# Small levels of a triangular inverse kept as compact 32x32 blocks, and merged with block-diagonal 128x128 weights

**Profiler page.** One profiled execution on the slowest core, in us unless ns is written; L12 is line 12 of the kernel. 1 busy time (PEld: TensorE's weight loads), 2 busy tenths in 40 slices (PEclk: granted clock), 3 DMA queues, 4 the chain that ended last, 5 costly groups with the idle time before them and its releaser, 6 DMA issues. The chain is left out here.

```text
span 1166.8 us, 24888 instructions; the slowest of 8 cores (1138.3 to 1166.8 us)
## 1 busy us (share of the span) xinstructions
PE 1007.7 (86%) x9900; PEld 730.9 (63%) x9914; DVE 668.2 (57%) x1553; ACT 464.5 (40%) x1347; POOL 331.0 (28%) x169
## 2 busy tenths in 40 slices
PE   5777889877998888997688799985999899998998
PEld 3266776666866667666587655553556466666665
DVE  3868777776677766878564232266774333334433
ACT  3534635445445345453453221114773334333111
POOL 2564351644425433436434100044600000000000
PEclk9888999988899889998998799996888799997999
DMA  4361220512214222202320302313720004000431
GB/s 120 120 197 63 97 96 14 166 45 93 67 62 131 70 84 74 73 19 73 106 80 1 108 28 82 98 37 109 219 72 1 0 1 151 1 1 1 115 108 55
DMA packets 56066, 88.54 MB, mean 76 GB/s; under 512 B 6192, under 2 KB 25104, under 8 KB 55952
## 3 DMA queue, kind: packets, MB, share of 16 engines
q1 hardware_dynamic: 55680, 86.69, 23.5%
q10 hardware_dynamic: 272, 0.26, 0.1%
HBM read 82.74 MB, written 4.19 MB: 75 GB/s over the span
## 5 line engine op out<-in xcount | busy, mean ns | idle before, releaser
L621 POOL TENSOR_TENSOR KQ<-KT,dec 128x2048 f32<-128x2048 f32 x28 | 132.2, 4720 | 128.2 <-PE bankQ L818 110.8
L752 ACT ACTIVATE R<-ktm 32x128 f32<-32x128 f32 x320 | 98.2, 307 | 154.4 <-DVE ktm L1287 151.4
L818 PE MATMUL bankQ<-KQ 128*128 128x128 f32 x896 | 138.9, 303 | 5.4 <-issue 5.1
L818 PEld LDWEIGHTS bankQ<-KQ 128*128 128x128 f32 x896 | 122.6, 210 | 15.8 <-issue 12.2
L818 PE MATMUL bankP<-XT,W 128*128 128x512 f32 x192 | 99.6, 644 | 20.5 <-DVEq L1111 18.5
L1244 DVE TENSOR_TENSOR Bl<-bankQ,mask 128x256 f32<-128x256 f32 x112 | 46.8, 418 | 58.5 <-PE bankQ L818 56.6
L1595 PE MATMUL e_bank_d<-e_dn,e_hT 128*128 128x256 f32 (+1 forms) x288 | 77.1, 398 | 0.0
L818 PE MATMUL bankD<-Ysb,R 128*32 128x32 f32 (+2 forms) x2304 | 63.3, 210 | 13.5 <-issue 13.5
L1646 DVE TENSOR_TENSOR e_hT<-e_sg,e_bank_u 128x512 f32<-128x512 f32 (+2 forms) x54 | 27.2, 507 | 82.4 <-PE e_bank_u L1581 68.6
L818 PEld LDWEIGHTS bankP<-XT,W 128*128 128x128 f32 x192 | 35.2, 203 | 57.4 <-issue 27.7
L818 PE MATMUL bankY<-ktm,Bl 128*32 128x32 f32 x2560 | 40.9, 204 | 31.4 <-DVE Aqk L1245 19.4
(11 more groups left out here) (286 smaller groups left out, 2147.0 us busy)
## 6 DMA issues: line engine op xcount, KB each, us to landing
dec<-decay SPq DMA_DIRECT2D x144, 256.0 KB
e_gu<-in_L_ffn_gate_up SPq DMA_DIRECT2D x18, 368.0 KB, 3.1
e_gu<-in_L_ffn_gate_up SPq DMA_DIRECT2D x9, 512.0 KB, 3.4
e_dn<-in_L_ffn_down SPq DMA_DIRECT2D x36, 128.0 KB, 3.3
l_W<-in_L_ffn_kv_wT SPq DMA_DIRECT2D x8, 512.0 KB, 9.2
decay<-KQ SPq DMA_DIRECT2D x9, 256.0 KB, 2.0
W<-in_L_attn_Wv SPq DMA_DIRECT2D x4, 512.0 KB, 4.4
W<-in_L_attn_Wk SPq DMA_DIRECT2D x4, 512.0 KB, 5.4
```

The costliest lines, as they stand in the source:

```text
L621: nc.gpsimd.tensor_tensor(KQ[k % 2][:, 0, :], KT[:, :], d, ALU.mult).then_inc(scaled, 1)
L752: last = nc.scalar.activation(out[near(j), :, near(j)], source[near(j), :, :], ACT.Copy)
L818: return nc.tensor.matmul(out, lhsT, rhs, start=first, stop=last)
```

**Timings so far.**

- time, median of 3 runs: 1161.26 us
- profiled execution, span of the slowest core: 1166.8 us (the other cores 1138.3 to 1166.7)
- PE, matmuls: 1007.7 us busy, 86%
- PEld, weight loads: 730.9 us, 63%
- DVE (VectorE): 668.2 us, 57%
- ACT (ScalarE): 464.5 us, 40%
- POOL (GpSimd): 331.0 us, 28%
- pair products, `bankQ<-KQ`, x896: 138.9 us, 303 ns each
- DVE keeps their parts, `Bl` and `Aqk`, x112 each: 46.8 and 57.1 us, 418 and 510 ns each
- 32-row merges, `bankY<-ktm,Bl` x2560 and `bankD<-Ysb,R` x2304: 40.9 and 63.3 us
- ACT spreads R to the diagonal, x320: 98.2 us, 307 ns each
- POOL scales keys by decay, x28: 132.2 us, 4720 ns each

**Computes.**

```python
q = short_conv(x @ Wq, conv_q); k = short_conv(x @ Wk, conv_k); v = short_conv(x @ Wv, conv_v)
q = l2norm(q) * DK ** -0.5
k = l2norm(k)                                  # 16 heads, DK = DV = 128, T = 512
g = -exp(A_log) * softplus(x @ Wf1 @ Wf2 + dt_bias)     # decay, by groups of 16 channels
beta = sigmoid(x @ Wb)
def step(S, (qt, kt, vt, gt, bt)):
    S = S * exp(gt)
    S = S + kt * (bt * (vt - kt @ S))
    return S, qt @ S
y = rmsnorm(o * silu(x @ Wg + bg)) * norm_w @ Wo
```

**Patch.** Levels 0 to 4 work on all 16 cells at once. Pair products, B, T, R, Y and the query part are held compact, [128, 16, 32], four 32-row blocks on top of each other. Pair products use 32 columns of weights and 32 moving columns a block. Before each merge ScalarE copies B, and after it R, to the diagonal of a cleared 128x128 operand, and one matmul a cell merges its four blocks. Levels 5 and 6 become products of the 32 and 64 rows that take part, their transposes are computed as products and not by a transpose, and ScalarE moves their results. The norms' small arithmetic moves from VectorE to GpSimd, silu of the gates moves ahead of the levels, `ktm` is copied by ScalarE, the first two decay products of a group start in the chunk recurrence of the one before, and the bookkeeping of PSUM banks is rewritten (`Units`). New tiles are cleared once by VectorE; R is cleared by GpSimd in later groups. The core of the diff:

```diff
-        Bl = sb("Bl", [P, LEVELS, 2, 4, P])
-        Tm = sb("Tm", [P, CELLS, P])
+        KQP = KQ[1]
...
-        Ysb = sb("Ysb", [P, 2, 4, HALF])
+        Bc = [sb(f"Bc{l}", [P, CELLS, NEAR]) for l in range(SMALL)]
+        Bd = [sb(f"Bd{j}", [P, CELLS, P]) for j in range(2)]
+        Aqc = sb("Aqc", [P, CELLS, NEAR])
+        Tc = sb("Tc", [P, CELLS, NEAR])
+        Rc = sb("Rc", [P, CELLS, NEAR])
+        Ysb = sb("Ysb", [P, CELLS, NEAR])
+        B5 = sb("B5", [P, CELLS, NEAR])
+        BY = sb("BY", [P, CELLS, HALF])
+        Tm = sb("Tm", [P, CELLS, HALF])
         R = sb("R", [P, CELLS, P])
...
+            def norms(which, grp):
+                pool.wait_ge(squared, 2 * SLOTS * grp + SLOTS * (which + 1))
+                v = slice(which * CELLS, (which + 1) * CELLS)
+                then(nc.gpsimd.tensor_scalar(ss[:, v], sq[:, v], 1e-6, None, ALU.add))
+                then(nc.gpsimd.tensor_tensor(rr[:, v], ss[:, v], mhalf[:, :], ALU.pow))
+                if which == 0:
+                    bt = flat(beta[:, SLOTS * grp:SLOTS * (grp + 1), :])
+                    if grp == 0:
+                        pool.wait_ge(d_act, 5)
+                    then(nc.gpsimd.tensor_tensor(brk[:, :], rr[:, v], bt, ALU.mult))
+                    nc.gpsimd.tensor_tensor(cc[:, :], brk[:, :], rr[:, v], ALU.mult).then_inc(norm_ready, 1)
+                else:
+                    then(nc.gpsimd.tensor_scalar(rq[:, :], rr[:, v], float(DH) ** -0.5, None, ALU.mult))
+                    then(nc.gpsimd.tensor_scalar(rq2[:, :], rq[:, :], 1.0 / DH, None, ALU.mult))
+                    nc.gpsimd.tensor_tensor(rq2[:, :], rq2[:, :], rq[:, :], ALU.mult).then_inc(norm_ready, 1)
+            def scale_y(c, grp):
...
+                def spread_b(l):
+                    k = SMALL * grp + l
+                    act.wait_ge(b_ready, k + 1)
+                    if k >= 2:
+                        act.wait_ge(*YU.full(("a", *divmod(k - 2, SMALL))))
+                    for j in range(NEARS):
+                        last = nc.scalar.activation(Bd[k % 2][near(j), :, near(j)], Bc[l][near(j), :, :], ACT.Copy)
+                    last.then_inc(Bd_spread, 1)
+                def spread_r(l):
+                    s = 1 << l
+                    act.wait_ge(R_ready, SMALL * grp + l + 1)
+                    if grp and l == 0:
+                        act.wait_ge(R_cleared, grp)
+                    for j in range(NEARS):
+                        to, of = R[near(j), :, near(j)], Rc[near(j), :, :]
+                        if l:
+                            to, of = upper(to, s), upper(of, s)
+                        last = nc.scalar.activation(to, of, ACT.Copy)
+                    last.then_inc(R_spread, 1)
...
+                for b in range(TPB):
+                    silu_gates(b)
+                spread_b(0)
+                spread_b(1)
+                for l in range(SMALL - 1):
+                    spread_r(l)
+                    if more and l >= 2:
+                        if l == 2:
...
+                def pairs(l):
+                    x = ("pairs", grp, l)
+                    s = 1 << l
+                    pe.wait_ge(scaled, NL * grp + l + 1)
+                    pe.wait_ge(q_scaled, LEVELS * grp + l + 1)
+                    pe.wait_ge(*QU.free(x))
+                    for t in range(CELLS):
+                        for j in range(NEARS):
+                            out = QU.tile(x)[near(j), t * NEAR:(t + 1) * NEAR]
+                            kq = KQ[l % 2][:, :, tokens(t, j)]
+                            last = mm(out.rearrange("p (w n s) -> p w n s", w=2, s=s), kq[:, 0, :],
+                                      kq.rearrange("p w (n two s) -> p w n two s", two=2, s=s)[:, :, :, 1, :])
+                    last.then_inc(Q_written, 1)
...
+                def merge_a(l):
+                    x = ("a", grp, l)
+                    pe.wait_ge(Bd_spread, SMALL * grp + l + 1)
+                    if l:
+                        pe.wait_ge(T_ready, SMALL * grp + l)
+                    pe.wait_ge(*YU.free(x))
+                    for t in range(CELLS):
+                        last = mm(bankY[:, t * NEAR:(t + 1) * NEAR], Bd[(SMALL * grp + l) % 2][:, t, :],
+                                  Tc[:, t, :] if l else near_eye[:, :])
+                    last.then_inc(Y_written, 1)
+                def merge_b(l):
+                    pe.wait_ge(y_ready, (SMALL + 1) * grp + l + 1)
+                    pe.wait_ge(R_spread, SMALL * grp + l)
+                    pe.wait_ge(*DU.free(("t", grp, l)))
+                    for t in range(CELLS):
+                        last = mm(bankD[:, t * NEAR:(t + 1) * NEAR], R[:, t, :], Ysb[:, t, :])
+                    last.then_inc(D_written, 1)
...
+                for l in range(SMALL):
+                    merge_a(l)
+                    if l < 2:
+                        turn_values(2 * l)
+                        turn_values(2 * l + 1)
+                    elif more:
+                        if l == 2:
+                            pe.wait_ge(w_loaded, 48 * (grp + 2))
+                        project(l - 2, grp + 1)
+                    if l:
+                        merge_b(l)
+                    if l + 2 < SMALL:
+                        pairs(l + 2)
+                    elif l + 2 == SMALL:
+                        near_pairs(0)
+                        near_pairs(1)
+                far_pairs(0)
+                far_pairs(1)
+                join_a()
+                if more:
+                    project(SLOTS - 1, grp + 1)
+                join_b()
+                far_pairs(2)
+                far_pairs(3)
+                far_a(0)
+                far_a(1)
+                far_b(0)
+                far_b(1)
...
-                        if l < SMALL:
-                            for j in range(NEARS):
-                                last = mm(bankY[near(j), i * NEAR:(i + 1) * NEAR], Bl[:, l, b % 2, i, near(j)],
-                                          Tc[:, 4 * b + i, :])
-                            continue
...
-                for n in range(PAIRS + 3):
-                    if more and n in V_STEPS:
-                        i = V_STEPS.index(n)
-                        if i == 0:
-                            pe.wait_ge(w_loaded, 48 * (grp + 2))
-                        project(i, grp + 1)
-                    for lag, part in enumerate((pairs, merge_a, merge_b, turn)):
-                        if 0 <= n - lag < PAIRS:
-                            part(n - lag)
-                    if 0 <= n - KT_STEP < SLOTS:
-                        turn_keys(n - KT_STEP)
...
+            for l in range(SMALL):
+                nc.vector.memset(Bc[l][:, :, :], 0.0)
+            nc.vector.memset(Bd[0][:, :, :], 0.0)
+            nc.vector.memset(Bd[1][:, :, :], 0.0).then_inc(zero_set, 1)
+            nc.vector.memset(R[:, :, :], 0.0).then_inc(zero_set, 1)
+            nc.vector.memset(Aqk[:, :, :], 0.0).then_inc(zero_set, 1)
+            nc.vector.memset(Tm[:, :, :], 0.0).then_inc(zero_set, 1)
...
+                def take_pairs(l):
+                    x = ("pairs", grp, l)
+                    s = 1 << l
+                    own = mask[:, l, :].unsqueeze(1).broadcast_to([P, CELLS, NEAR // 2])
+                    own = own.rearrange("p i (n s) -> p i n s", s=s)
+                    dve.wait_ge(*QU.full(x))
+                    if l:
+                        dve.wait_ge(pairs_ready, SMALL * grp + l)
+                    else:
+                        dve.wait_ge(diag_ready, grp + 1)
+                    if grp:
+                        dve.wait_ge(Bd_spread, SMALL * (grp - 1) + l + 1)
+                    bank = QU.tile(x)[:, :].rearrange("p (i w n s) -> p w i n s", i=CELLS, w=2, s=s)
+                    nc.vector.tensor_tensor(upper(Bc[l][:, :, :], s), bank[:, 0], own, ALU.mult).then_inc(b_ready, 1)
+                    nc.vector.copy_predicated(upper(Aqc[:, :, :], s), own.bitcast(I32), bank[:, 1]
+                                              ).then_inc(pairs_ready, 1)
+                def take_a(l):
+                    dve.wait_ge(*YU.full(("a", grp, l)))
+                    nc.vector.tensor_tensor(Ysb[:, :, :], cells(bankY[:, :], NEAR),
+                                            cc[:, :].unsqueeze(2).broadcast_to([P, CELLS, NEAR]),
+                                            ALU.mult).then_inc(y_ready, 1)
+                def take_b(l):
+                    s = 1 << l
+                    t = Tc[:, :, :]
+                    if l:
+                        x = ("t", grp, l)
+                        dve.wait_ge(*DU.full(x))
+                        nc.vector.tensor_tensor(lower(t, s), lower(t, s), lower(cells(bankD[:, :], NEAR), s),
+                                                ALU.subtract).then_inc(T_ready, 1)
+                    else:
+                        dve.wait_ge(y_ready, (SMALL + 1) * grp + 1)
```

(225 more changed lines are left out.)

687 lines of the change are left out of this document (293 added, 394 removed).

**Effect.** Slower: a run takes 4.3% more time than it did.

The changed kernel takes 1210.99 us (median of 5 runs, 1202.78 to 1216.52); the kernel before took 1153.01 us beside it (1151.14 to 1168.05). The ratio is 1.0434, with a 95% interval of 1.0376 to 1.0492: slower, where 1,105 us was forecast.

What follows compares the result with a forecast made beforehand. TensorE was taken to set most of the merge stage's pace, with short VectorE waits. Work, waits and exposed steps were put at -15 us in each of four groups, -60 us, less about 3 us for clearing: 1,105 us, range 1,075 to 1,145.

Steps and rivals of the forecast that it cites:

- the nine full-weight passes: Small-level merges on TensorE: 32 full 128x128 instructions take 3.4 us instead of 1.6 us; nine passes add 16 us a group.
- The saving foreseen: Merge stage, once in each of four groups: from 88.6 to about 73 us, -15 us a group, -60 us in all.
- clearing the new tiles: On VectorE at the start of the kernel: gives back about 3 us of the saving.
- The load of VectorE: Pairs in the merge stage: 5 steps of 256 columns instead of 28, 23 x 0.92 = -21 us.
- the waits for VectorE: TensorE's waits in the merge stage, roughly 12 us a group, should mostly go.
- TensorE's work: Merge stage: shorter pair products, dearer full-weight merges, narrower levels five and six and the diagonal sum to about -11 us a group.
- newly exposed steps: Product, scaling, product, subtraction in series per level, and the tail on ScalarE's copies: 6 us a group net.
- The rival named in the prediction: Per-level series not covered: about 15 us a level, 105 us a stage, 1,228 us; slower by over 2% had 0.08.

**Why the prediction was wrong.**

The prediction was 1,105 us, and the kernel took 1210.99 us, slower than the 1153.01 us before it.

- **The main cause.** The change turns each merge of the small levels into one product a cell with full 128x128 weights and 32 moving columns, and strings 32 such instructions together. In those passes TensorE was granted 0.50 of its clock, 1.2 GHz, for most of the time: 6.8 us a pass where a clock of 0.94 gave 3.8 us. The five small levels of the second group took 73.1 us at a mean clock of 0.62. With nothing altered but the moving operand, up to 128 columns instead of 32 with the surplus overwritten, they took 52.0 us at 0.96, and the kernel took 1106.99 us, 0.9604 of the kernel before (0.9567 to 0.9641). Over the four groups the small levels of this core took 319.6 us with 32 columns and 203.3 us with 128, 116 us less; the two kernels lie 104 us apart.
- **The step that failed** is the price of the nine full-weight passes: "Eight such instructions take 0.84 us, so 32 of them take 3.4 us; nine such passes add 16 us". The row it used, 0.84 us for eight, was at full clock, with 64 moving columns and among pair products of 128. In the changed kernel the second group's nine passes came to 46.9 us from start to start, not 9 x 3.4 = 31 us, and the first group's to 58.7 us: four of the nine were slow in the second group, eight in the first. The clock was carried over unspoken from one instruction mix to another. The half clock also stretched what stood between: a projection of four instructions takes 3.56 us instead of 1.8 us.
- **The Trainium skill, "TensorE: Matmul & The Clock Gate", section "What's actually happening",** says that the clock is gated by how busy TensorE has recently been, with 1.2 GHz as the default and 2.4 GHz once it is busy. Both levels stand in the trace of the changed kernel (0.50 in the slow passes, 1.00 from 347.2 to 383.0 us, in a chunk recurrence). The busy row of the profile doesn't tell which of them is granted, however: PE was busy for 73.09 of the 73.10 us in which the clock was 0.62.
- **The saving foreseen was there, once the clock was back, but not in full in the kernel's time.** The forecast was 15 us less in each group, 60 us in all, less 3 us for clearing the new tiles. With 128 moving columns the second group, from recurrence to recurrence, takes 131.4 us (157.66 to 289.04) against 152.9 us (164.33 to 317.18) before, 21 us less; over the cores it is 131 to 139 us against 149 to 155 us. The other groups of this core are shorter by 7, 19 and 13 us, so that it stands 60 us ahead at the last recurrence (45 to 65 us over the cores). The kernel's time gains 4.0% of 1154.0 us, 46 us, and not the 57 us of the sum. The load of VectorE fell by 148 us, 85 us of it in the parts of pair products that it keeps, where 21 us in each of four groups was forecast, and PE no longer waits for it in the small levels.
- **Two readings behind that sum were off as well.** The prediction put the waits for VectorE at roughly 12 us a group. Of the 13.8 us that PE stood idle in the second group's merge stage before, the profile puts 5.3 us to VectorE and 6.7 us to "issue", that is to nothing it shows. And its terms, -11 us of TensorE's work, -12 us of waits and 6 us of newly exposed steps, add to -17 us as they stand, where the forecast carried -15.
- **The rival named in the prediction was not the one that came.** It was a level whose steps stand in series uncovered, 15 us a level and 1,228 us in all. The measured level, 73.1 / 5 = 14.6 us, and the measured time lie near it by luck, for the steps were covered: PE was busy for all but 0.01 of the 73.1 us, and with filled columns the same order of work is faster than the kernel before.
- **The full weights by themselves cost as well.** Put into the kernel before, with all else as it was, they made it 1.0653 times as long (1.061 to 1.0695). At full clock a batch of four cells took 0.81 us instead of 0.39 us, and the clock fell too: it was 0.81 in the small levels of the second group, and 0.50 on all eight cores from 600 to 660 us, in the last group, where over half of the loss on core 2 arose (40 of 75 us). With the thin products put back into the changed kernel it took 1144.18 us (ratio 0.9906, 0.9856 to 0.9956), so the rest of the rewrite brings no loss on balance. It gains less than full weights with filled columns: in the second group's small levels PE stood idle for 19.6 of 57.8 us, in waits on issue, and the clock was 0.71. The stops come mostly 127 or 128 matmuls apart, which points to the loading of the program; no run has shown it.
- **What is open.** That the moving columns matter under full weights is shown by changing them alone. Why the clock came back for some passes with 32 columns and not for others, more in one group or core than in another, was not tried. Nor was the part of the projections: with full weights in the kernel before, the last group, which has none of them in its merge stage, ran 83.7 us of that stage at half clock on core 2.

**What to carry to other kernels.**

A price read from a row holds at the clock of that row. When a change makes the moving operands narrower under full weights, also work out the sum at half clock, and look at the granted clock of the stretch rather than at the busy share. Look at every group and core: one group at 0.81 said little here about another at 0.50. Where such a stream is bound by its weight loads, idle moving columns can be filled with products that the next instruction overwrites: here that took nothing from the pass (3.7 us with 32 columns at clock 0.96, 3.6 to 3.8 us with 128) and brought back 21 us in the second group, and 116 us over the four groups of that core.

**What the runs showed of the hardware that was not expected.**

- With the same weight loads in the same order, the small levels of the second group were granted 0.62 of the clock with 32 moving columns a product, 0.90 with 64 and 0.96 with 128, and took 73.1, 53.6 and 52.0 us. In the last group, without projections between, it was 0.55, 0.77 and 0.98.
- Pair products of 128 columns between the batches did not keep the clock up: with full weights in the kernel before, 83.7 us of the last group ran at 0.50 on core 2, with PE and its weight loads busy all the time.
- The same work was granted different clocks on the cores of one execution. The second attention, which the change doesn't touch, has a window of 85.0 us at 0.80 on core 2 of the kernel before, and one of 74.2 us at 0.98 in the changed kernel. First the window of the kernel before, then that of the changed kernel:

```profile
801.00:886.00 85.00, 80.97 (x757) 47.32 (x769) 65.60 (x167) 64.83 (x161) 24.13 (x12) 0.80 0.38 116
```

```profile
858.30:932.50 74.20, 70.44 (x757) 42.35 (x769) 64.77 (x167) 64.04 (x161) 24.14 (x12) 0.98 0.43 134
```

The changed kernel did not bring this about. In the kernel before only cores 2 and 3 were slow there: from the first to the last of the transposes `c_bank_t<-ident,c_s` they took 86.6 us, and the other six took 76.1 us, as all eight do in the changed kernel. So the 34 us between the two longest spans say too little of what the merges lost. At the last group's recurrence the changed kernel was 678.02 - 617.31 = 61 us behind on core 2, and 36 to 57 us on the other cores. Each is one profiled execution, and why two cores had the lower clock was not tried.
